# Two directions of edges, one sort moved in among the edge steps, and expert tiles of 256 slots

## The chip, the cores and the metric

The kernel runs on one core of a Trainium2 chip. The core has five engines that run side by side and meet only at semaphores: TensorE (PE, matmuls and transposes; its weight loads are listed as PEld), VectorE (DVE), ScalarE (ACT), GpSimd (POOL) and SyncE (SP), which only issues DMAs. The metric is the device time in microseconds of one execution; lower is better.

## The reference, cut to what matters

A graph attention layer in two directions over 200,000 edges and 6,250 nodes of 256 values (4 heads of 64), and behind it a mixture of 8 experts, of which each node takes two.

```python
def _gat_dir(x, src, dst, W, a_src, a_dst, b):
    h = (x @ W).reshape(N, H, C)
    es = jnp.sum(h * a_src, axis=-1)
    ed = jnp.sum(h * a_dst, axis=-1)
    e = jax.nn.leaky_relu(es[src] + ed[dst], SLOPE)
    emax = jax.ops.segment_max(e, dst, num_segments=N)
    p = jnp.exp(e - emax[dst])
    denom = jax.ops.segment_sum(p, dst, num_segments=N)
    alpha = p / denom[dst]
    out = jax.ops.segment_sum(alpha[:, :, None] * h[src], dst, num_segments=N)
    return out.reshape(N, H * C) + b
...
out_s2d = _gat_dir(x, src, dst, W1, a_src1, a_dst1, b1)
out_d2s = _gat_dir(x, dst, src, W2, a_src2, a_dst2, b2)
x = x + 0.5 * out_s2d + 0.5 * out_d2s          # x was normalised for the two calls
...
h = gelu(einsum('end,edh->enh', xe, W1) + b1)   # 8 experts, 256 -> 1024
y = einsum('enh,ehd->end', h, W2) + b2          # 1024 -> 256, two experts a node, weighted
```

## The kernel before, in words

The stages run one behind the other, each in a block of its own, and every engine waits at the end of a block.

**sort_edges.** Each edge becomes one 32-bit key (block of 128 target nodes, target in the block, source row). The 128 x 2048 keys of a direction are sorted by a bitonic network. A *column* is one compare step of the network over all keys: two DVE instructions, L177 with the minimum and L178 with the maximum, each over 1024 pairs a partition (L188 and L189, or L182 and L183, where signs are turned too). Columns alternate between two tiles `keys`. 15 times a direction (the *sides*) the keys are turned, that is transposed: PE transposes 128 x 128 pieces into PSUM (L292) and ACT copies them to a third tile, `kept` (L276). A last piece unpacks the sorted keys into `src_row`, `target` and `item_acc` (L419 to L431). The loop `for r in range(DIRS)` does this for direction 0 and then for direction 1; L347 to L355 pack a direction's keys, L370 to L380 its filling.

**node_tables** computes the rows `h_table` of both directions.

**edge_sums** takes the sorted edges of both directions in items of 128 edges, 1616 items a direction, 4 items a *step*, so 808 steps, of which the first 404 belong to direction 0. Of a step, POOL issues four indirect gathers (L749, one an item, into a ring `rows` of 8 steps); ACT makes the 0/1 matrix `hot` (L777, L781), copies the turned one (L765), takes the exponentials (L769, L772) and copies the indices for the gathers eight steps ahead (L759); PE turns `hot` into a PSUM tile, two of them in turn (L812), looks up the target's logit (L822) and makes the four sums (L836); DVE adds the logits (L853, L861, L867), weighs the gathered rows (L874) and adds each of the four sums to its accumulator (L890). `loop` writes out the first and the last 8 steps and runs the others in a hardware loop of 8 steps. The order on each engine is that of the code.

**combine** routes the nodes; **experts** takes the routed rows in tiles of `TILE` = 384 slots, 40 tiles whatever the input. Of a tile PE does `hps` (L1347, two inputs of 128 into 8 blocks of 128 hidden units), the transposes of the next tile's rows (L1337) and `yps` (L1359); SP loads rows (L1307) and the 1 MB of each weight matrix (L1310, L1313) one tile ahead, into two buffers. A last stage, "back", gathers each node's two results with POOL's indirect DMAs (L1433), and DVE adds them (L1448).

## Time and profile before

| what | value |
|---|---|
| median of 3 runs | 6612.95 us (6612.94 to 6614.34) |
| the profiled execution | 6623.71 us, its span 6621.6 us |
| busy share of the span | PE 67%, DVE 59%, POOL 50%, ACT 42% |
| sort, both directions | from the start to about 984 us |
| node tables | 984 to about 1171 us |
| edge steps | 1171 to about 5233 us |
| routing | 5233 to about 5618 us |
| experts | 5618 to about 6478 us |
| back | 6478 us to the end |

The page that the profiler's record is condensed to gives the busy time of each engine, the span in 40 slices of 165.5 us, and the costliest groups of instructions, each with what its engine waited for ahead of it. A stage is read from its own slices and rows, since the share over the span mixes stages with different limits.

### The profile page before, as it was taken

The numbers are of one execution on the slowest core, as the hardware profiler recorded it, in microseconds if no ns is written. First come the engines' busy times: TensorE is split into PE (matmuls) and PEld (weight loads), VectorE is DVE, ScalarE is ACT, GpSimd is POOL, SyncE is SP. The second block draws the span as 40 slices with busy tenths as digits, with TensorE's granted clock in tenths as the row PEclk, the third lists the DMA queues.
The fourth block names the chain that finished last, engine by engine and source line by source line (L and its number), as shares of the span: only waits on it lengthen the run. The fifth ranks groups of instructions, "written<-read, shape, count | busy, mean of one in ns | idle before, by whom it ended". The sixth has DMA issues, their size and how long they took to land. (4 is left out here: it accounts for less than half of the span.)

```text
span 6621.6 us, 106333 instructions
## 1 busy us (share of the span) xinstructions
PE 4429.0 (67%) x17791; PEld 3169.3 (48%) x17792; DVE 3925.7 (59%) x8737; ACT 2794.9 (42%) x8293; POOL 3298.9 (50%) x3437
## 2 busy tenths in 40 slices
PE   0110116677878777787778787787877434999991
PEld 0110115455555555555555555555555332777770
DVE  9999985666666666666666666666666682000002
ACT  8100112555555555555555555555555211222220
POOL 0000000677777777777777777777777605000005
PEclk9655557788888888888888888888888655999995
DMA  2000003333333333333433333333333302344343
GB/s 105 0 0 0 0 12 112 97 106 107 106 106 106 106 106 106 106 106 106 106 106 106 106 106 106 106 106 107 106 106 106 99 0 103 127 139 137 129 135 121
DMA packets 273987, 622.92 MB, mean 94 GB/s; under 512 B 58712, under 2 KB 147614, under 8 KB 272920
## 3 DMA queue, kind: packets, MB, share of 16 engines
q0 software_dynamic: 164544, 456.15, 25.3%
q1 hardware_dynamic: 109400, 166.31, 7.4%
q8 instruction: 13, 0.21, 0.0%
q14 instruction: 30, 0.25, 0.0%
HBM read 558.48 MB, written 63.75 MB: 94 GB/s over the span
## 5 line engine op out<-in xcount | busy, mean ns | idle before, releaser
L749 POOL DMA_INDIRECT edges_rows<-h_table,edges_idx x3232 | 3063.8, 948 | 1023.3 <-issue 766.9
L836 PE MATMUL edges_sums<-edges_rows,edges_hot 128*128 128x260 f32 x6464 | 2186.5, 497 | 6.7 <-DVE all_acc L890 2.0
L890 DVE TENSOR_TENSOR all_acc<-all_acc,edges_sums 128x260 f32 x3232 | 1368.7, 423 | 582.2 <-issue 560.7
L836 PEld LDWEIGHTS edges_sums<-edges_rows,edges_hot 128*128 128x128 f32 x6464 | 1486.7, 241 | 304.6 <-DVE all_acc L890 7.2
L822 PE MATMUL edges_found<-all_pieces,edges_hot_t 128*128 x3232 | 597.1, 185 | 672.8 <-issue 390.2
L777 ACT ACTIVATE edges_away<-all_row_bf,edges_less_target 128x128 bf16<-128x128 bf16 x3232 | 1019.7, 386 | 1.1 <-DVE edges_less_target L893 1.1
L874 DVE TENSOR_TENSOR edges_rows<-edges_rows,edges_weight 128x1024 f32<-128x1024 f32 x808 | 980.8, 1214 | 7.6 <-ACT edges_weight L772 0.3
L769 ACT ACTIVATE edges_rows<-edges_z_edge 128x16 f32<-128x16 f32 x808 | 174.3, 216 | 1778.3 <-DVE edges_z_edge L867 1778.3
L822 PEld LDWEIGHTS edges_found<-all_pieces,edges_hot_t 128*128 128x128 bf16 x3232 | 312.9, 97 | 1065.3 <-issue 1055.1
L812 PE MATMUL edges_turned_hot<-all_ident,edges_hot 128*128 128x128 f32 x3232 | 609.5, 320 | 191.9 <-ACT edges_hot L781 191.8
L812 PEld LDWEIGHTS edges_turned_hot<-all_ident,edges_hot 128*128 128x128 f32 x3232 | 467.1, 168 | 464.5 <-ACT edges_hot L781 337.0
L861 DVE TENSOR_TENSOR edges_branch<-edges_rows,edges_logit 128x32 f32<-128x32 f32 x808 | 155.4, 192 | 871.1 <-DMA edges_rows<-h_table,edges_idx 871.0
L292 PE MATMUL sort_turned_keys<-all_ident,sort_keys 128*128 128x128 f32 x480 | 106.9, 414 | 768.1 <-DVE sort_keys L178 762.4
L781 ACT ACTIVATE edges_hot<-edges_away,all_ones 128x512 f32<-128x512 bf16 x808 | 583.1, 722 | 26.2
L524 POOL PARTITION_ALL_REDUCE nodes_bound<-nodes_tops x1 | 0.4, 399 | 1127.5 <-DVE nodes_tops L586 1127.5
L1433 POOL DMA_INDIRECT all_acc<-result_rows,all_slot x98 | 97.7, 997 | 907.3 <-PEq L1423 877.7
L1409 DVE COPY all_acc<-ffn_yps 128x256 f32<-128x256 f32 x120 | 51.0, 425 | 778.6 <-PE ffn_yps L1359 778.6
L292 PEld LDWEIGHTS sort_turned_keys<-all_ident,sort_keys 128*128 128x128 f32 x480 | 95.9, 222 | 778.8 <-DVE sort_keys L178 772.0
L765 ACT CAST edges_hot_t<-edges_turned_hot 128x512 bf16<-128x512 f32 x808 | 465.6, 576 | 2.9 <-PE edges_turned_hot L812 2.9
L1384 ACT ACTIVATE ffn_hid<-ffn_hps,ffn_vec 128x384 f32<-128x384 f32 x320 | 186.0, 581 | 606.3 <-PE ffn_hps L1347 606.3
L1347 PE MATMUL ffn_hps<-ffn_xe,ffn_w 128*128 128x384 f32 x1280 | 421.0, 487 | 3.3 <-DMA ffn_w<-in_L_ffn_W 3.3
L1359 PE MATMUL ffn_yps<-ffn_w,ffn_hid 128*128 128x256 f32 x1920 | 421.0, 379 | 0.0
(206 smaller groups left out, 3641.8 us busy)
## 6 DMA issues: line engine op xcount, KB each, us to landing
ffn_w<-in_L_ffn_W SPq DMA_DIRECT2D x80, 1024.0 KB, 7.4
edges_rows<-h_table,edges_idx POOLq DMA_INDIRECT x3232
slot_rows<-sort_zeros SPq DMA_DIRECT2D x8, 1920.0 KB, 24.0
ffn_xs<-slot_rows SPq DMA_DIRECT2D x40, 384.0 KB, 3.4
result_rows<-all_acc SPq DMA_DIRECT2D x40, 384.0 KB, 3.0
h_table<-all_acc SPq DMA_DIRECT2D x14, 910.0 KB, 5.6
mix_u_all<-in_x SPq DMA_DIRECT2D x1, 6144.0 KB, 21.0
all_acc<-in_x SPq DMA_DIRECT2D x6, 896.0 KB, 10.9
```

The costliest lines, as they stand in the source:

```text
L292: last = nc.tensor.transpose(turned[:, cols], of[:, cols], k.ident[:])
L749: nc.gpsimd.indirect_dma_start(out=rows[:, u, j, :], out_offset=None, in_=table, in_offset=bass.IndirectOffsetOnAxis(ap=idx[:, u, j:j + 1] ...
L765: nc.scalar.copy(hot_t[:, u % 2], turned[u % 2][:]).then_inc(turned_read, 1)
L777: last = nc.scalar.activation(away[:, u % 2, j, :], k.row_bf[:], ACT.Abs, bias=less_target[:, bass.ds(n * J + j, 1)])
L781: nc.scalar.activation(hot[:, u % R], away[:, u % 2], ACT.Relu, bias=k.ones[:, 0:1], scale=-1.0).then_inc(hot_made, 1)
L812: last = nc.tensor.transpose(turned[u % 2][:, j, :], hot[:, u % R, j, :], k.ident[:])
L822: last = nc.tensor.matmul(found[:, j].rearrange("p v t -> p (v t)"), hot_t[:, u % 2, j, :], k.pieces[:, bass.ds(acc, 1), :, :].rearrange(" ...
L836: nc.tensor.matmul(sums[j][:], hot[:, u % R, j, :], rows[:, u, j, :], start=True, stop=True).then_inc(summed, 1)
L874: v.tensor_tensor(h, h, weight[:].unsqueeze(3).to_broadcast([P, J, HEADS, C]), ALU.mult).then_inc(weighed, 1)
L890: v.tensor_tensor(a, a, sums[j][:], ALU.add).then_inc(added, 1)
L1347: last = mm(hps[hb % NH][:], w1s[u][:, kt, hb * P:(hb + 1) * P], xe[:, kt, :], start=kt == 0, stop=kt == 1)
L1359: last = mm(yps[b % 2][:], hid[:, hb, b * P:(b + 1) * P], w2s[u][:, hb, :], start=hb == 0, stop=hb == HB - 1)
```

## The change

Direction 0 is sorted as before (the turned keys go to the free one of the two `keys` tiles instead of `kept`). Of direction 1 only the keys are packed ahead of the edge steps. Its 171 columns are done during the steps of direction 0: `place_columns` lays a half column (the minimum or the maximum alone) behind `weigh` in each step from step 3, two halves in a step whose number is a multiple of 8, and leaves three steps free at each of the 15 sides. It comes to 342 half columns in 330 steps, the last in step 377. At a side PE turns the keys in four banks of 512, two in each of two steps, into one PSUM tile, and ACT copies each to `keys`. The bank of that tile comes from `turned`, of which one is left for `hot`. The first 408 steps are written out on PE, DVE and ACT; POOL keeps its loop. The unpacking of direction 1 takes three steps from step 378. Tiles of the mixing stage are laid over `src_row`, `less_target` and `keys`. Experts' tiles have 256 slots: 56 tiles, two row blocks each.

```diff
-TILE = 3 * P
+TILE = 2 * P
...
+def place_columns(n, end):
...
+    for column in range(len(COLUMNS) + 1):
+        if side < len(SIDE_ENDS) and column == SIDE_ENDS[side]:
+            at = 1 - COLUMNS[column - 1][1]
+            for x in range(4):
+                turned[(n + 1 + x // 2, x % 2)] = [(side, at, x)]
+            n, side = n + 3, side + 1
+        if column < len(COLUMNS):
+            for part in range(2):
+                placed.setdefault((n, 0), []).append((column, part))
+                if part or n % DENSE:
+                    n = n + 1
...
+                dve.wait_ge(half_kept, 2 * SIDES)
+                for _ in unpack(v, steps, k, 0, keys[1 - at], keys[at]):
+                    pass
+                pack_edges(1)
+                pack_filling(1)
...
-        turned = [t.ps(f"turned_hot{i}", [P, J, P]) for i in range(2)]
+        turned = t.ps("turned_hot", [P, J, P])
+        turned_keys = t.ps("turned_more_keys", [P, BANK])
...
+                def keep_bank(n, x):
+
+                    for side, at, x in at_step(TURNED, n, x):
+                        act.wait_ge(bank_turned, 4 * side + x + 1)
+                        nc.scalar.copy(k.keys[1 - at][:, x * BANK:(x + 1) * BANK], turned_keys[:]).then_inc(bank_kept, 1)
+
                 def step(n, u, i):
                     if comes(n + 3):
                         keep_turned(n + 3, u + 3)
+                    keep_bank(n, 0)
                     if comes(n + 2):
                         weights(n + 2, u + 2)
+                    if is_step(n, FIRST - R):
+                        act.wait_ge(k.unpacked, DIRS)
                     if comes(n + 5):
                         make_hot(n + 5, u + 5)
+                    keep_bank(n, 1)
...
                     pe.wait_ge(hot_made, n + 1)
-                    after(pe, turned_read, n - 1)
+                    after(pe, turned_read, n)
...
+                def turn_bank(n, x):
+
+                    for side, at, x in at_step(TURNED, n, x):
+                        pe.wait_ge(compared, 2 * SIDE_ENDS[side])
+                        after(pe, bank_kept, 4 * side + x)
...
+                def sort_some(n):
+
+                    for column, part in at_step(PLACED, n, 0):
+                        bit, at, first, lean, side = COLUMNS[column]
+                        if part == 0:
+                            if side:
+                                dve.wait_ge(bank_kept, 4 * side)
+                            after(dve, compared, 2 * column)
+                        exchange(v, k.keys[1 - at][:], k.keys[at][:], bit, first, lean, (part,)).then_inc(compared, 1)
...
                     if comes(n + 1):
                         weigh(n + 1, u + 1)
+                    sort_some(n)
```

On DVE, inside an edge step, before: from the last piece of the logits (L867) over the fourth sum of a step, the weighing of the next rows and the first sum of the next step.

```order
L867 SCALAR_TENSOR_TENSOR edges_z_edge<-edges_branch 128x16
L890 REGISTER_ALU x2
L890 ISA
L890 TENSOR_TENSOR all_acc<-all_acc,edges_sums 128x260
L874 TENSOR_TENSOR edges_rows<-edges_rows,edges_weight 128x4x256
L732 TENSOR_LOAD all_item_acc
L732 ISA x2
L890 REGISTER_ALU
L890 ISA
L890 TENSOR_TENSOR all_acc<-all_acc,edges_sums 128x260
```

The same place after, in a step of direction 0 (L971, L1012, L978 and L812 are L867, L890, L874 and L732 of before).

```order
L971 SCALAR_TENSOR_TENSOR edges_z_edge<-edges_branch 128x16
L1012 REGISTER_ALU x2
L1012 ISA
L1012 TENSOR_TENSOR all_acc<-all_acc,edges_sums 128x260
L978 TENSOR_TENSOR edges_rows<-edges_rows,edges_weight 128x4x256
L178 TENSOR_TENSOR all_keys<-all_keys 128x1024
L812 TENSOR_LOAD all_item_acc
L812 ISA x2
L1012 REGISTER_ALU
L1012 ISA
L1012 TENSOR_TENSOR all_acc<-all_acc,edges_sums 128x260
```

One instruction over 1024 elements, with both of its inputs in SBUF, now stands between the weighing and the first sum.

On PE, from the last look-up of a step over the sums to the next step's transposes, before.

```order
L822 MATMUL edges_found<-all_pieces,edges_hot_t 128x24
L836 MATMUL edges_sums<-edges_rows,edges_hot 128x260 x4
L812 MATMUL edges_turned_hot<-all_ident,edges_hot 128x128 x4
L732 TENSOR_LOAD all_item_acc
L732 ISA x2
```

The same place after, in one of the 30 steps that turn two banks of keys (L911, L940 and L901 are L822, L836 and L812 of before).

```order
L911 MATMUL edges_found<-all_pieces,edges_hot_t 128x24
L922 MATMUL edges_turned_more_keys<-all_ident,all_keys 128x128 x4
L940 MATMUL edges_sums<-edges_rows,edges_hot 128x260 x2
L922 MATMUL edges_turned_more_keys<-all_ident,all_keys 128x128 x4
L940 MATMUL edges_sums<-edges_rows,edges_hot 128x260 x2
L901 MATMUL edges_turned_hot<-all_ident,edges_hot 128x128 x4
```

Eight transposes came in, four ahead of the sums and four in their middle.

## Rows read from the trace of the kernel before

**Rows 1.** The page: DVE and POOL busy in tenths, 40 slices of the span.

```profile
DVE  9999985666666666666666666666666682000002
...
POOL 0000000677777777777777777777777605000005
```

**Rows 2.** The timeline (start us, us, engine...), DVE, unpacking and packing between the directions.

```profile
493.73 1.53 DVE L419 TENSOR_SCALAR all_src_row<-sort_kept 128x1616 int32<-128x1616 int32 x1 [2.81 <-ACT sort_kept L276]
...
502.14 1.89 DVE L347 TENSOR_SCALAR sort_moved<-sort_ends 125x1600 int32<-125x1600 int32 x2
...
512.72 0.96 DVE L177 TENSOR_TENSOR sort_keys<-sort_keys 128x768 f32<-128x768 f32 x1
```

**Rows 3.** The timeline, DVE, two halves of a column and the sort's end.

```profile
967.03 1.23 DVE L177 TENSOR_TENSOR sort_keys<-sort_keys 128x1024 f32<-128x1024 f32 x1
968.17 1.22 DVE L178 TENSOR_TENSOR sort_keys<-sort_keys 128x1024 f32<-128x1024 f32 x1
...
982.82 0.57 DVE L431 TENSOR_TENSOR all_item_acc<-sort_pair 1x404 int32<-1x404 int32 x1
```

**Rows 4.** Groups of the sort, 0:1010 (mean ns | idle before): a small instruction.

```profile
L380 DVE TENSOR_TENSOR sort_keys<-sort_acc_no_i,sort_filling 128x49 int32<-128x49 int32 x2 | 0.4, 212 | 0.1
```

**Rows 5.** Groups of the edge steps, 1182:5236 (busy us, mean ns | idle before, releasers).

```profile
L749 POOL DMA_INDIRECT edges_rows<-h_table,edges_idx x3225 | 3056.2, 948 | 983.0 <-issue 765.1 <-ACT edges_idx L759 199.1 <-PE edges_sums L836 18.9
```

**Rows 6.** The timeline of one edge step, POOL and DVE.

```profile
3000.80 0.95 POOL L749 DMA_INDIRECT edges_rows<-h_table,edges_idx  x1 [0.30 <-issue]
...
3002.13 0.42 DVE L890 TENSOR_TENSOR all_acc<-all_acc,edges_sums 128x260 f32 x1 [0.20 <-issue]
...
3003.62 0.19 DVE L861 TENSOR_TENSOR edges_branch<-edges_rows,edges_logit 128x32 f32<-128x32 f32 x1 [1.07 <-DMA edges_rows<-h_table,edges_idx]
...
3005.20 1.21 DVE L874 TENSOR_TENSOR edges_rows<-edges_rows,edges_weight 128x1024 f32<-128x1024 f32 x1
...
3005.82 0.95 POOL L749 DMA_INDIRECT edges_rows<-h_table,edges_idx  x1 [0.30 <-issue]
...
3006.33 0.42 DVE L890 TENSOR_TENSOR all_acc<-all_acc,edges_sums 128x260 f32 x1
...
3007.07 0.95 POOL L749 DMA_INDIRECT edges_rows<-h_table,edges_idx  x1 [0.30 <-ACT edges_idx L759]
```

**Rows 7.** The page, DMA issues: the back stage's gathers and their us to landing.

```profile
all_acc<-result_rows,all_slot POOLq DMA_INDIRECT x98, 2.8
```

**Rows 8.** Groups, 5600:6621: DVE's additions of the back stage.

```profile
L1448 DVE SCALAR_TENSOR_TENSOR all_acc<-all_acc,all_share 128x256 f32<-128x256 f32 x98 | 40.0, 478 | 96.4 <-DMA all_acc<-result_rows,all_slot 96.4
```

**Rows 9.** The timeline of the back stage, POOL's gathers beside DVE's additions.

```profile
6501.66 0.95 POOL L1433 DMA_INDIRECT all_acc<-result_rows,all_slot  x1 [0.30 <-issue]
6501.98 2.86 DVE L1448 SCALAR_TENSOR_TENSOR all_acc<-all_acc,all_share 128x256 f32<-128x256 f32 x7 [6.44 <-DMA all_acc<-result_rows,all_slot]
6502.91 1.16 POOL L1433 DMA_INDIRECT all_acc<-result_rows,all_slot  x1 [0.30 <-issue]
6504.38 1.28 POOL L1433 DMA_INDIRECT all_acc<-result_rows,all_slot  x1 [0.30 <-issue]
```

**Rows 10.** The timeline of two edge steps, PE and ACT.

```profile
3003.45 1.14 PE L822 MATMUL edges_found<-all_pieces,edges_hot_t 128*128 x4 [0.87 <-issue]
...
3004.57 3.53 PE L836 MATMUL edges_sums<-edges_rows,edges_hot 128*128 128x260 f32 x8
...
3006.84 0.58 ACT L765 CAST edges_hot_t<-edges_turned_hot 128x512 bf16<-128x512 f32 x1
...
3007.89 0.82 PE L812 MATMUL edges_turned_hot<-all_ident,edges_hot 128*128 128x128 f32 x4
...
3009.48 2.02 PE L836 MATMUL edges_sums<-edges_rows,edges_hot 128*128 128x260 f32 x8
```

**Rows 11.** Stretches 1172:3200 and 5623:6478 (us; busy of PE, PEld, DVE, ACT, POOL; PEclk; DMA share; GB/s).

```profile
1172.00:3200.00 2028.00, 1608.90 (x6458) 1129.10 (x6458) 1288.28 (x3221) 1126.26 (x3645) 1534.34 (x1619) 0.82 0.39 106
...
5623.00:6478.00 855.00, 854.66 (x3434) 632.44 (x3434) 57.31 (x158) 234.12 (x398) 0.00 (x0) 1.00 0.39 132
```

**Rows 12.** The timeline of one experts' tile, PE and SP.

```profile
6008.87 10.48 PE L1347 MATMUL ffn_hps<-ffn_xe,ffn_w 128*128 128x384 f32 x32
...
6012.27 0.38 SPq L1310 DMA_DIRECT2D ffn_w<-in_L_ffn_W  x1
...
6019.19 0.82 PE L1337 MATMUL ffn_turned_x<-all_ident,ffn_xs 128*128 128x128 f32 x6
...
6019.85 10.53 PE L1359 MATMUL ffn_yps<-ffn_w,ffn_hid 128*128 128x256 f32 x48
6030.21 1.13 PE L1347 MATMUL ffn_hps<-ffn_xe,ffn_w 128*128 128x384 f32 x3
```

**Rows 13.** The experts' weights, 6000 to 6060 us: time to landing.

```profile
DMA to landing us min/median/max: 5.7/7.5/9.2
```

More of the change, by code:

```diff
@@ new lines @@
+COLUMNS, SIDE_ENDS = network()
+def place_columns(n, end):
+    placed, turned = {}, {}
+    at, side = 0, 0
+    for column in range(len(COLUMNS) + 1):
[9 more added lines that the diff above has]
+                    n = n + 1
+    assert n + 3 <= end
+    return placed, turned, n
@@ L214, in sort_edges @@
         filling = t.sb("filling", [P, WIDTH], I32)
-        keys = [t.sb(f"keys{i}", [P, WIDTH], F32) for i in range(2)]
-        kept = t.sb("kept", [P, WIDTH], F32)
         bound = t.sb("bound", [EP, NB], F32)
@@ L275, in _ @@
                             cols = slice((2 * x + h) * HALF, (2 * x + h + 1) * HALF)
[L276 removed]
+                            last = nc.scalar.copy(keys[1 - at][:, cols], turned[:, cols])
                         last.then_inc(half_kept, 1)
+                    at = (at + 1 + (WIDE_BITS if n % 2 else n // 2 + 1)) % 2
             @block.tensor
@@ L714, in edge_sums, with is_step, at_step, loop @@
         with nc.Block() as block:
-            def loop(eng, step):
-                for n in range(R):
-                    step(n, n, 0)
-                with eng.Fori(1, STEPS // R - 1) as i:
+            def is_step(n, m):
+                return isinstance(n, int) and n == m
+            def at_step(table, n, x):
+                return table.get((n, x), ()) if isinstance(n, int) else ()
+            def loop(eng, step, alone=R):
+                for n in range(alone):
+                    step(n, n % R, n // R)
+                with eng.Fori(alone // R, STEPS // R - 1) as i:
                     for u in range(R):
@@ L803, in _ @@
                 weights(1, 1)
-                loop(act, step)
+                loop(act, step, ALONE)
             @block.tensor
@@ L843, in _ @@
                 look_up(1, 1)
-                loop(pe, step)
+                loop(pe, step, ALONE)
             @block.vector
```

314 lines of the change are left out of this document (180 added, 134 removed).

## The prediction

> **What bounds the kernel now.** I read the 40 slices first [rows 1]: DVE is the busy engine up to about slice 6, the two sorts, where POOL does nothing; in the edge steps no engine is full, POOL and DVE stand at 7 and 6 tenths. The groups of that stretch and a timeline of one step say what sets its pace [rows 5, 6]: POOL's indirect gathers follow one another every 1.25 us (0.95 busy and 0.30 to the next, of 983 us idle nearly all is such gaps of 0.3), four to a step, so 5.01 us a step, and 3232 of them give 4048 us. DVE waits in each step for a gather to land (1.07 us ahead of L861). So the edge stage is bound by POOL's issue, and DVE has about 1.1 us to spare a step. In the experts PE is busy 854.7 of 855 us with the clock at 1.00, that is 2.4 GHz [rows 11]: bound by PE.
>
> **Part 1, the second sort leaves its place.** Direction 1 takes DVE from 502.14 [rows 2] to 983.39 (982.82 + 0.57) [rows 3], 481.2 us, nothing beside it. What stays is the packing, 512.72 - 502.14 = 10.6 us [rows 2], and ten small instructions for the filling, some 2.4 us (each about 0.21 + 0.03 us, by the row of L380 [rows 4]). Removed: 481.2 - 10.6 - 2.4 = **468 us**, all on the path. Direction 0 keeps its columns; its unpacking changes by under 1 us.
>
> **Part 2, half columns in the steps: DVE's side.** A half costs 968.17 - 967.03 = 1.14 us start to start [rows 3]. DVE's step without waiting: 5.01 less the wait of 1.07, and less the 0.08 by which an instruction starts before the end of the one ahead where nothing holds it (3005.20 + 1.21 against 3006.33 [rows 6]), 3.86 us. With a half: 5.00 us. It just fits under POOL's 5.01, and what does not fit is caught by the ring of 8 steps. The 12 steps with two halves are late by 1.1 us each and are made up for later, in direction 1's steps, which have no sort, if not before. On DVE's side alone the sort would cost nothing.
>
> **Part 3, half columns in the steps: POOL's side.** This is the term that decides. A half column reads both inputs from SBUF; the step's long instruction of before, L874, reads one of its two from PSUM, and beside it a gather keeps its 948 ns [rows 5, 6]. The back stage shows what a DVE instruction with two SBUF inputs does [rows 8, 9]: seven of them in 2.86 us, 0.48 long and so (2.86 - 0.48)/6 = 0.396 us apart. The gather that starts at 6502.91, during the third (6502.77 to 6503.25), takes 1.16 us instead of 0.95; the one at 6504.38, just behind the start of the seventh (6504.36 to 6504.84), takes 1.28; the one at 6501.66, ahead of the first, takes 0.95. Both long ones fit one rule: a gather that starts while such an instruction reads waits until 0.13 us before the instruction's end, once, and isn't held again by the next. The Trainium skill ("SBUF — State Buffer", section "Who interferes with whom") says that a DVE instruction with two SBUF inputs contends with a GpSimd instruction that reads SBUF, and that the later of two contenders is blocked fully, not slowed. By that the edge steps lose the 95 us below; without it they lose some 8 (rival a). The trace agrees, with +0.21 and +0.33 us.
>
> A half column reads for 1.22 - 0.13 = 1.10 us, close to the 1.25 between gathers, so which gather it meets is a matter of phase. The phase is fixed where POOL bounds: L861 starts when a gather has landed, 2.8 us behind its start [rows 7], so the gather of 3000.80 releases L861 at 3003.62, L874 starts at 3005.20, and what follows it at 3006.33 [rows 6]. There the half will stand, from 5.53 to 6.63 us behind the gather that released the step. Gathers start 5.01 and 6.27 behind it (3005.82, 3007.07). The first is clear; the second is held to 6.63, by 0.36 us. That shifts the next step's release by 0.36, whose gather then comes just past the previous half's end and is not held, and so on: the hold d follows d' = 0.36 - d, mean **0.18 us a step**. 330 steps x 0.18 = **59 us**. It is lost on POOL itself, so no ring brings it back. A step becomes 5.19 us against DVE's 5.00.
>
> **Part 4, where the phase slips.** When DVE is late, its step isn't tied to a landing and the halves meet gathers at any phase: a share 1.10/1.25 of them, by 0.55 us in the mean, so 0.48 us a half and a POOL step of 5.49. DVE gains 5.49 - 5.00 = 0.49 a step until it is tied again. Each late microsecond so costs two steps x (0.48 - 0.18) = 0.6 us. The 12 double steps: 12 x 1.1 us late, 8 us. At a side, DVE loses nothing in its three free steps (spare: 3 x 1.15 = 3.5 us), but PE gets 16 transposes in two steps (4 take 0.82 us [rows 10]), and each bank but the first waits for ACT's copy of the one before (0.58 us), which stands behind ACT's wait for DVE in one case and behind the next `hot` in the other. I take 5 to 6 us of delay to the first half column behind a side, 3.5 of it covered, 2 to 3 late: 15 x 2.5 x 0.6 = 23 us. The ring hides DVE's lateness itself. The unpacking (about 9 us of DVE in three steps, by the 502.14 - 493.73 that it takes in the sort [rows 2]) stands where no half follows and is caught by the ring. Sum of parts 3 and 4: 59 + 8 + 23 = 90, rounded up to **95 us** for the first steps and the change of loop. Bounds: nothing, if no gather is ever held; 342 x 1.10 = 376 us, if each half holds a gather for its whole read. I take the low part since the only row with a hold that starts mid-instruction (6502.91) shows the remainder, not the whole. A gain is excluded: no gather is removed.
>
> **Part 5, the single `turned`.** The transposes of `hot` now wait for ACT's copy of the previous ones, 0.58 us later than the matrix (3006.84 + 0.58 [rows 10]). PE's fast step is 0.82 + 0.87 + 1.14 + 2.02 = 4.85 us, and the sums are needed by DVE later than before by the half. Taken at 0; without that cover 0.58 us a step in direction 1's 404 steps only where PE bounds, which the 1.07 us of DVE's spare covers again.
>
> **Part 6, tiles of 256 slots.** A tile is 6030.21 - 6008.87 = 21.34 us, times 40 = 854 us. `yps` takes 6030.21 - 6019.85 = 10.36 us for 48 records of 256 columns, 0.216 each, with the same weight loads as `hps` will have [rows 12]. New tile: 32 x 0.216 for `hps`, 4 x 0.11 for transposes (0.66 for 6), 32 x 0.216 for `yps` = 14.26 us, times 56 = 799 us. Gain **55 us**. Cover: the weights of the next tile but one are issued 3.4 us into a tile (6012.27) and take 5.7 to 9.2 us [rows 13], so they are there after at most 12.6 of 14.26 us. If that fails, each microsecond over costs 56 us.
>
> **Sum**, against the profiled execution: 6623.7 - 468 - 55 + 95 = 6195.7; it stands 10.8 above the median, so 6185 as a median. I say **6185 us**.
>
> **Rivals.**
> (a) *Gathers are not held by a half column.* The two long gathers of the back stage would come from something else, such as its own landings. Then parts 3 and 4 vanish but for some 8 us: 6098. Against: 0.95 returns at once when the additions end [rows 9].
> (b) *The phase never ties*, since DVE's step with a half is a little longer than 5.00 and the ring fills: 342 x 0.48 = 164 us and some 15 for the full ring, 6269; with whole holds 376: 6466. For: the spare of part 2 is 0.01 us, by differences of rows. Against: as soon as POOL is held, its step is longer than DVE's.
> (c) *The sides are serial.* PE, ACT and DVE hand each bank round once a step: 15 x 6 us over what is taken above, 90 us: 6275.
> (d) *The weights bound the experts.* A tile then moves 2.6 MB (2 x 1 MB of weights, rows in and out) in 14.26 us, 180 GB/s where the stretch now shows 132 [rows 11]; at 1 to 2 us over a tile it is 6240 to 6295.
> (e) *Slower than before.* PE's sums take 3.53 us in one step and 2.02 in another [rows 10], and the mean granted clock of the stretch is 0.82, between the levels of 1.2 and 2.4 GHz [rows 11]; I read the long ones as those at 1.2 GHz. If PE's gaps in the longer steps kept it at 1.2 GHz, a step would need 0.82 + 0.87 + 1.14 + 3.53 = 6.4 us: 404 x 1.39 = 562 us for direction 0, 6613 - 523 + 562 = 6652. It decides from a mean step of 6.30 us on (5.01 + 523/404). Against: at 6.4 us PE has no gaps, and in the experts, where it has none, the clock is 1.00.
>
> **How the numbers follow.** Forecast 0.50 (6140 to 6235), (a) 0.12, (b) 0.20, (c) 0.10, (d) 0.04, (e) 0.04. The range of 8 in 10 takes the forecast, (c), the lower half of (b) and (a): 6095 to 6320. A measurement can tell 0.2%, 13 us, from no change. Faster by more: all but (e) and the far end of (b), 0.95; slower 0.04; within 0.2% 0.01.
>
> **What would show it.** The second sort's rows gone from before the node tables and these starting near 516 us. In direction 0's steps: L749's mean over 950 ns, by about 45 ns a gather if the phase ties (0.18 over 4), 120 if it doesn't, 0 by (a), and longest gathers near 2.0 us at most; steps of direction 1 still at 5.01. DVE's wait ahead of its L861 small but not gone in the steps with a half. In the experts a tile of 14.3 us without waits for weights. The forecast is wrong if a step of direction 0 takes over 5.4 us in the mean, or if DVE, not POOL, has no idle time there.

## The result, and the profile after

| | before | after | forecast |
|---|---|---|---|
| median, us | 6613.65 (4 runs, 6612.94 to 6614.93) | 6142.45 (4 runs, 6140.84 to 6143.52) | 6185 (6095 to 6320) |
| ratio, 95% interval | | 0.9287 [0.9271, 0.9303] | |
| profiled execution, its span | 6623.71, 6621.6 | 6143.52, 6141.7 | |

The change takes 471 us off, 7.1%. By the medians it is 42.5 us faster than the forecast of 6185. Against the profiled execution the forecast was 6195.7; it took 6143.5, 52 us less. The two differ because the profiled execution of before stands 10.1 us above the median of before, and that of after 1.1 us above its own, so the stage differences below add up to 479.9 us and not to 471. All the stages below are in microseconds from the start of the span, read as the first or last instruction of the stage in the timelines.

| mark | before | after | difference | forecast for this stage |
|---|---|---|---|---|
| node tables start | 984.0 | 517.0 | -467.0 | -468 |
| first gather of the edge steps | 1172.5 | 707.0 | -465.5 | 0 more |
| direction 0's 1616 gathers | 2025.0 | 2072.3 | +47.3 | +95 |
| direction 1's 1616 gathers | 2022.8 | 2018.2 | -4.6 | 0 |
| first turn of the experts' rows | 5618.3 | 5194.8 | -423.5 | |
| the end of the last `yps` | 6477.8 | 5998.9 | -478.9 | -55 more |
| end | 6621.6 | 6141.7 | -479.9 | |

Everything but one row came out within 2 us of its term (direction 1 within 5). That one row is the sort's price in the edge steps, half of what was forecast. Part of the two edge rows isn't the sort's doing: the gathers that nothing holds take 948 ns in the trace of before and 945 ns in that of after, in both directions, which is 4 to 5 us a direction (more on this under the experiments).

The page of after, three of its slice lines (tenths in 40 slices of 153.5 us), which answer to [rows 1]:

```profile
DVE  9996688887777787776666666666666781000002
...
POOL 0000377777777777777777777777777405000006
PEclk9656788888888888888888888888888655999995
```

DVE is full for three slices instead of six; then, beside POOL's 7, it stands at 7 and 8 through direction 0 and at 6 in direction 1. TensorE's granted clock stands at 8 tenths in the edge steps, as before.

The timeline of after, DVE (start us, us, engine...): the last instruction of direction 1's filling and the first of the node tables.

```profile
516.14 0.21 DVE L451 TENSOR_TENSOR all_keys<-sort_acc_no_i,sort_filling 128x49 int32<-128x49 int32 x1
516.99 0.27 DVE L600 MEMSET all_acc<- 128x256 f32 x1 [0.64 <-PEq L331]
```

The groups of after (busy us, mean ns | idle before it, releasers): POOL's gathers in direction 0 (707 to 2779), those in direction 1 (2779 to 4797), and DVE's half columns and its `add_source` (L965, L861 of before) in direction 0. [Rows 5] has the gathers of before.

```profile
L829 POOL DMA_INDIRECT edges_rows<-h_table,edges_idx x1616 | 1560.4, 966 | 550.0 <-issue 421.5 <-PE edges_sums L940 75.9 <-ACT edges_idx L839 52.6
...
L829 POOL DMA_INDIRECT edges_rows<-h_table,edges_idx x1615 | 1526.3, 945 | 491.8 <-issue 381.9 <-ACT edges_idx L839 96.8 <-PE edges_sums L940 13.1
...
L178 DVE TENSOR_TENSOR all_keys<-all_keys 128x1024 f32<-128x1024 f32 x308 | 377.2, 1227 | 6.6 <-ACT all_keys L868 6.6
...
L965 DVE TENSOR_TENSOR edges_branch<-edges_rows,edges_logit 128x32 f32<-128x32 f32 x403 | 74.5, 185 | 1.2 <-DMA edges_rows<-h_table,edges_idx 0.6
```

Two things are new. POOL is busy 1560.4 us in direction 0, where 1616 gathers of 948 ns would be 1532, 28 us more (32.5 us of holds, since the gathers that are not held take 945 ns here). And its idle time is 550.0, where the gaps of 0.30 alone make 493 (the group is also charged the 38 us ahead of the first gather): it waits some 20 us. The last line speaks against Part 3: DVE waits 0.6 us for landings in the whole of direction 0, not 1.07 a step, and the forecast wanted that wait "small but not gone". DVE is hardly ever tied to a landing there.

The experts' stage: windows (us, busy of PE, PEld, DVE, ACT, POOL, granted clock, DMA share, GB/s), then two starts of `hps` a tile apart, then the weights on the page (count, KB, us to landing).

```profile
5195.00:5999.00 804.00, 800.70 (x3808) 704.16 (x3808) 56.54 (x167) 270.35 (x561) 0.00 (x0) 1.00 0.55 182
```

```profile
5400.56 7.07 PE L1470 MATMUL ffn_hps<-ffn_xe,ffn_w 128*128 128x256 f32 x32
...
5414.82 1.46 PE L1470 MATMUL ffn_hps<-ffn_xe,ffn_w 128*128 128x256 f32 x6
```

```profile
ffn_w<-in_L_ffn_W SPq DMA_DIRECT2D x112, 1024.0 KB, 7.3
```

A tile is 14.26 us, as worked out in Part 6 (14.25 in the median of all starts); PE stays full at the high clock while the stretch moves 182 GB/s (180 were forecast).

### The profile page after: what moved, and what is told of

Its sections match the earlier page's. It is cut to its first block and busy times, and to the rows that moved or that the text cites. A ratio compares the mean times of both kernels' runs of the same rounds, so it can differ in the third digit from the quotient of the medians.

```text
span 6141.7 us, 101200 instructions
## 1 busy us (share of the span) xinstructions
PE 4262.2 (69%) x18159; PEld 3173.6 (52%) x18160; DVE 3858.3 (63%) x8485; ACT 2825.0 (46%) x8453; POOL 3322.2 (54%) x3437
## 5 line engine op out<-in xcount | busy, mean ns | idle before, releaser
L940 PE MATMUL edges_sums<-edges_rows,edges_hot 128*128 128x260 f32 x6464 | 2130.4, 486 | 3.7 <-DVE all_acc L1012 1.4
L1012 DVE TENSOR_TENSOR all_acc<-all_acc,edges_sums 128x260 f32 x3232 | 1367.7, 423 | 682.9 <-issue 531.9
L940 PEld LDWEIGHTS edges_sums<-edges_rows,edges_hot 128*128 128x128 f32 x6464 | 1459.5, 237 | 277.7 <-DVE all_acc L1012 3.6
L857 ACT ACTIVATE edges_away<-all_row_bf,all_less_target 128x128 bf16<-128x128 bf16 x3232 | 1019.8, 386 | 0.0
L911 PE MATMUL edges_found<-all_pieces,edges_hot_t 128*128 x3232 | 581.4, 185 | 618.2 <-issue 331.3
L978 DVE TENSOR_TENSOR edges_rows<-edges_rows,edges_weight 128x1024 f32<-128x1024 f32 x808 | 980.1, 1213 | 3.2 <-ACT edges_weight L852 0.3
L911 PEld LDWEIGHTS edges_found<-all_pieces,edges_hot_t 128*128 128x128 bf16 x3232 | 311.1, 97 | 991.1 <-issue 980.5
L901 PE MATMUL edges_turned_hot<-all_ident,edges_hot 128*128 128x128 f32 x3232 | 584.8, 311 | 304.1 <-ACT edges_hot_t L845 260.9
L178 DVE TENSOR_TENSOR all_keys<-all_keys 128x1024 f32<-128x1024 f32 (+2 forms) x744 | 736.5, 1020 | 12.6 <-ACT all_keys L868 6.6
L901 PEld LDWEIGHTS edges_turned_hot<-all_ident,edges_hot 128*128 128x128 f32 x3232 | 446.7, 164 | 568.6 <-ACT edges_hot L861 403.3
L861 ACT ACTIVATE edges_hot<-edges_away,all_ones 128x512 f32<-128x512 bf16 x808 | 583.3, 722 | 26.2
L1507 ACT ACTIVATE ffn_hid<-ffn_hps,ffn_vec 128x256 f32<-128x256 f32 x448 | 212.0, 473 | 524.8 <-PE ffn_hps L1470 524.8
L965 DVE TENSOR_TENSOR edges_branch<-edges_rows,edges_logit 128x32 f32<-128x32 f32 x808 | 152.3, 188 | 432.9 <-DMA edges_rows<-h_table,edges_idx 432.2
L1470 PE MATMUL ffn_hps<-ffn_xe,ffn_w 128*128 128x256 f32 x1792 | 397.8, 380 | 3.2 <-DMA ffn_w<-in_L_ffn_W 3.2
L1482 PE MATMUL ffn_yps<-ffn_w,ffn_hid 128*128 128x256 f32 x1792 | 396.0, 379 | 0.0
L1470 PEld LDWEIGHTS ffn_hps<-ffn_xe,ffn_w 128*128 128x128 f32 x1792 | 341.7, 191 | 50.4 <-issue 3.6
```

The source lines that it names most:

```text
L178: last = v.tensor_tensor(got, ends[0], ends[1], picks[part])
L857: last = nc.scalar.activation(away[:, u % 2, j, :], k.row_bf[:], ACT.Abs, bias=k.less_target[:, bass.ds(n * J + j, 1)])
L861: nc.scalar.activation(hot[:, u % R], away[:, u % 2], ACT.Relu, bias=k.ones[:, 0:1], scale=-1.0).then_inc(hot_made, 1)
L901: last = nc.tensor.transpose(turned[:, j, :], hot[:, u % R, j, :], k.ident[:])
L911: last = nc.tensor.matmul(found[:, j].rearrange("p v t -> p (v t)"), hot_t[:, u % 2, j, :], k.pieces[:, bass.ds(acc, 1), :, :].rearrange(" ...
L940: nc.tensor.matmul(sums[j][:], hot[:, u % R, j, :], rows[:, u, j, :], start=True, stop=True).then_inc(summed, 1)
```

## The experiments

All of them start from the changed kernel. "Direction 0" is the time from its first gather to direction 1's first; "held" sums what its gathers take over 949 ns, for those over 960 ns; "ring" sums POOL's gaps beyond 0.305 us, its waits for a step eight steps back: for the sums that free a place among the 8 steps of `rows`, or for the copy of the indices, which ACT makes in that same step. The v and x versions have one execution each in this table, on two chips, where before itself took 6623.5 and 6626.5 us; executions of the changed kernel lay between 6137.7 and 6144.3, its direction 0 between 2068.7 and 2072.3 (after, after_timed, x6_tile384).

| kernel | time us | direction 0 | held | ring |
|---|---|---|---|---|
| before | 6623.7 | 2025.0 | 0 | 0 |
| after | 6143.5 | 2072.3 | 32.5 | 19.7 |
| v1_plain: neither halves nor turns | 6102.4 | 2023.4 | 0.2 | 0.1 |
| v2_halves: halves, no turns | 6115.2 | 2042.9 | 22.3 | 0.1 |
| v3_turns: turns, no halves | 6100.3 | 2023.2 | 0.2 | 0.2 |
| v5_psum: halves with one input in PSUM | 6104.7 | 2025.2 | 0.4 | 0.2 |
| v6_short: halves of 896, not 1024 | 6154.2 | 2075.7 | 50.8 | 0.2 |
| x4_four_free: 4 free steps a side | 6129.1 | 2052.7 | 29.5 | 0.2 |
| x7_no_double: no double steps | 6127.2 | 2057.8 | 25.1 | 12.7 |
| x8_keep_first: x4, ACT's order changed | 6132.1 | 2056.0 | 31.6 | 0.2 |

The columns "held" and "ring" are the safer measure between rows. A gather that nothing holds takes 945 ns in the traces of after, v2_halves and x7_no_double, 947 in v1_plain, v3_turns and x4_four_free, and 948 in before, v5_psum, v6_short and x8_keep_first. It is the same in both directions of a trace, and the same in both traces of the changed kernel and in both of x7_no_double's. So up to 5 us of a difference in direction 0's time can come from this alone. No run shows its cause.

**The parts one by one: v1_plain, v2_halves, v3_turns.** Their common edit puts copies of direction 0's lists in direction 1's place and drops the unpacking and the waits on it:

```diff
                 pack_filling(1)
+                v.tensor_copy(k.src_row[:, ITEMS:], k.src_row[:, 0:ITEMS])
+                v.tensor_copy(k.less_target[:, ITEMS:], k.less_target[:, 0:ITEMS])
+                v.tensor_copy(k.item_acc[0:1, ITEMS // PACK:], k.item_acc[0:1, 0:ITEMS // PACK])
...
     PLACED, TURNED, UNPACK = place_columns(3, FIRST - 10)
+    PLACED, TURNED = {}, {}      # v1_plain; v2_halves empties TURNED alone, v3_turns PLACED alone
```

> Of the changed kernel, the half columns, the turns of direction 1's keys and its unpacking are left out, and direction 1 takes copies of direction 0's lists; the steps stay written out and the single PSUM tile for turned stays. Both theories: direction 0's 404 steps take 2018 to 2025 us (5.00 us a step, as in direction 1), where the changed kernel takes 2072; the whole 6095 to 6105 us. If it stays above 2040, the writing out or the single tile costs something by itself, and both theories are wrong.

> As v1_plain, but the 342 half columns stand in the steps; no turns, no waits for them, no unpacking. Theory 'sides': the half columns by themselves cost almost nothing, since DVE's step with one takes the same 5.00 us as POOL's four gathers and starts its half just behind a gather's start; direction 0 in 2020 to 2035 us, fewer than 30 gathers over 960 ns. Theory 'holds': the 33 us by which gathers are lengthened in the changed kernel come from the half columns and are lost on POOL; direction 0 in 2050 to 2060 us with some 80 gathers over 960 ns. My prediction on record would have 2085 us (0.18 us a step).

> As v1_plain, but the 60 turns of key banks (PE and ACT) stand in the steps; no half columns, no unpacking. Theory 'sides': without half columns DVE has 1.1 us to spare in each step, so what a side delays is made up for before the next; direction 0 in 2018 to 2030 us. Theory 'holds': the same, 2018 to 2025. If it is above 2045, PE's or ACT's own work bounds the steps.

The gathers of direction 0 in v1_plain, v2_halves and v3_turns, in that order (groups, as above; the count differs by a few records that are missing):

```profile
L833 POOL DMA_INDIRECT edges_rows<-h_table,edges_idx x1614 | 1529.0, 947 | 530.1 <-issue 390.4 <-ACT edges_idx L843 122.3 <-PE edges_sums L940 17.4
```

```profile
L833 POOL DMA_INDIRECT edges_rows<-h_table,edges_idx x1616 | 1550.7, 960 | 530.4 <-issue 413.6 <-PE edges_sums L940 60.6 <-ACT edges_idx L843 56.1
```

```profile
L833 POOL DMA_INDIRECT edges_rows<-h_table,edges_idx x1615 | 1529.8, 947 | 530.3 <-issue 402.6 <-ACT edges_idx L843 110.1 <-PE edges_sums L939 17.7
```

v1_plain and v3_turns came out as expected; v2_halves fell between its two theories (2020 to 2035 and 2050 to 2060), with 97 gathers over 960 ns. The halves alone, the 12 double steps among them, cost 2042.9 - 2023.4 = 19.5 us, all of it in the gathers' own time (1550.7 against 1529.0), none in idle time; by the sum of the holds it is 22.3. The turns alone cost nothing. The whole change costs 48.9, so 29.4 us more: 19.6 of idle time (550.0 against 530.4) and 9.7 of longer gathers (1560.4 against 1550.7). Not all of that comes of the meeting of halves and turns, since these three versions leave out the unpacking too. In after, the gathers behind the last half column, where the unpacking stands, are held for 5.0 us and POOL waits 3.4 us there, 8.4 in all. The meeting of halves and turns is left with some 21.

**Is it the second input in SBUF: v5_psum.** The same halves in the same steps and nearly of the same length (1213 ns), but with the second input in PSUM. Each is one instruction, where v2_halves has 30 of its 342 halves as two instructions over 512 elements.

```diff
-exchange(v, k.keys[1 - at][:], k.keys[at][:], bit, first, lean, (part,)).then_inc(compared, 1)
+v.tensor_tensor(k.keys[1 - at][:, part * 1024:part * 1024 + 1024].rearrange("p (a c) -> p a c", a=2),
+                k.keys[at][:, 0:1024].rearrange("p (a c) -> p a c", a=2),
+                turned_keys[:].unsqueeze(1).to_broadcast([P, 2, BANK]), ALU.min).then_inc(compared, 1)
```

> As v2_halves (direction 1 has copies of direction 0's lists, no turns, no unpacking), but each half column is replaced by one TENSOR_TENSOR over the same 1024 elements whose second input lies in PSUM. DVE's load stays, the second SBUF input goes. Theory 'held by the second SBUF input': no gather over 960 ns in direction 0, which takes 2023 to 2026 us, 17 to 20 less than v2_halves (2042.9), and DVE falls back slowly instead (the landing-to-L861 distance grows). Rival 'DVE's load': the 19.5 us of v2_halves come from DVE's step being longer than 5.01 us, and stay: 2040 to 2045.

The groups of v5_psum, its half columns on DVE and the gathers of direction 0:

```profile
L988 DVE TENSOR_TENSOR all_keys<-all_keys,edges_turned_more_keys 128x1024 f32<-128x1024 f32 x342 | 413.8, 1213 | 0.0
...
L833 POOL DMA_INDIRECT edges_rows<-h_table,edges_idx x1616 | 1532.5, 948 | 530.9 <-issue 416.8 <-PE edges_sums L940 58.5 <-ACT edges_idx L843 55.5
```

DVE has the same work (1213 ns each) and the gathers are back at 948 ns; direction 0 is 17.7 us shorter than in v2_halves. It isn't that the gathers miss the halves in time: in v5_psum 284 gathers start inside a half (50 ns behind its start to 0.13 us ahead of its end), and the longest takes 0.963 us; in v2_halves 96 do, and 95 of them take over 0.960 us. So the holds come from the second SBUF input, not from a lack of DVE time. One part of the expectation missed: DVE didn't fall back, it waited for landings 69 us in all. The Trainium skill ("SBUF — State Buffer", section "Who interferes with whom") says that an instruction with at most one SBUF input, outside the two-port modes, does not contend with GpSimd, and that one with two contends with a GpSimd instruction that reads SBUF; these two runs agree, 948 against 960 ns.

**The phase: v6_short.** Part 3's rule needs DVE tied to a landing, so its step clearly shorter than POOL's. Halves of 896 elements bring that about.

```diff
-exchange(v, k.keys[1 - at][:], k.keys[at][:], bit, first, lean, (part,)).then_inc(compared, 1)
+v.tensor_tensor(k.keys[1 - at][:, part * 1024:part * 1024 + 896], k.keys[at][:, 0:896],
+                k.keys[at][:, 1024:1920], ALU.min).then_inc(compared, 1)
```

> As v2_halves, but each half column is replaced by one TENSOR_TENSOR of two SBUF inputs over 896 elements, some 0.13 us shorter, so that DVE's step (4.88 us) is clearly shorter than POOL's. Theory 'tied to the landing', my step on record: DVE waits for a landing, the half starts 0.5 to 0.6 us behind a gather's start and reads past the next one's: held by some 0.26 us in every second step, 0.13 us a step, direction 0 in 2060 to 2070 us. Rival 'behind the gather': the halves settle in the gap between two gathers' starts and hold fewer of them than in v2_halves: 2025 to 2035 us.

Direction 0's gathers in v6_short (groups), then a step of it (timeline):

```profile
L833 POOL DMA_INDIRECT edges_rows<-h_table,edges_idx x1616 | 1583.1, 980 | 530.8 <-issue 390.2 <-ACT edges_idx L843 93.4 <-PE edges_sums L940 47.3
```

```profile
1302.44 0.95 POOL L833 DMA_INDIRECT edges_rows<-h_table,edges_idx  x1 [0.30 <-issue]
...
1305.31 0.19 DVE L965 TENSOR_TENSOR edges_branch<-edges_rows,edges_logit 128x32 f32<-128x32 f32 x1 [0.38 <-DMA edges_rows<-h_table,edges_idx]
...
1306.80 1.21 DVE L978 TENSOR_TENSOR edges_rows<-edges_rows,edges_weight 128x1024 f32<-128x1024 f32 x1
...
1307.93 1.08 DVE L988 TENSOR_TENSOR all_keys<-all_keys 128x896 f32<-128x896 f32 x1
1308.71 1.13 POOL L833 DMA_INDIRECT edges_rows<-h_table,edges_idx  x1 [0.30 <-issue]
...
1310.14 0.94 POOL L833 DMA_INDIRECT edges_rows<-h_table,edges_idx  x1 [0.31 <-issue]
```

This is the tied phase of Part 3. The gather of 1302.44 lands and releases L965 2.87 us later; the half stands 5.49 us behind it (forecast 5.53); the gather that starts inside the half, 0.78 us in, takes 1.13 us and so ends its hold (1308.71 + 1.13 - 0.95 = 1308.89) 0.12 us ahead of the half's end at 1309.01 (forecast 0.13). 232 gathers are held, 50.8 us in all. That is 0.15 us a step, where the expectation had a hold in every second step, 0.13 us a step and 2060 to 2070 us: the kind is right, the size a little low. The shorter instruction makes direction 0 33 us *longer* than the longer one of v2_halves (2075.7 against 2042.9; 50.8 against 22.3 us of holds), though each step gives DVE 0.14 us back.

With halves of 1024, DVE isn't tied. The timeline of after, DVE and POOL around one hold:

```profile
992.29 1.21 DVE L978 TENSOR_TENSOR edges_rows<-edges_rows,edges_weight 128x1024 f32<-128x1024 f32 x1
993.42 1.25 DVE L178 TENSOR_TENSOR all_keys<-all_keys 128x1024 f32<-128x1024 f32 x1
...
996.51 0.42 DVE L1012 TENSOR_TENSOR all_acc<-all_acc,edges_sums 128x260 f32 x1 [0.62 <-issue]
...
997.64 1.21 DVE L978 TENSOR_TENSOR edges_rows<-edges_rows,edges_weight 128x1024 f32<-128x1024 f32 x1
998.77 1.22 DVE L178 TENSOR_TENSOR all_keys<-all_keys 128x1024 f32<-128x1024 f32 x1
```

```profile
993.41 0.94 POOL L829 DMA_INDIRECT edges_rows<-h_table,edges_idx  x1 [0.30 <-PE edges_sums L940]
994.66 0.95 POOL L829 DMA_INDIRECT edges_rows<-h_table,edges_idx  x1 [0.31 <-issue]
...
998.41 0.95 POOL L829 DMA_INDIRECT edges_rows<-h_table,edges_idx  x1 [0.30 <-PE edges_sums L940]
999.66 1.15 POOL L829 DMA_INDIRECT edges_rows<-h_table,edges_idx  x1 [0.30 <-issue]
```

The half of 993.42 starts with a gather (993.41), the next gather starts 1.24 us in, behind the read: nobody waits. DVE's step is mostly 4.96 to 4.98 us, a little less than POOL's 5.00 to 5.01, and in about one of ten steps 5.3, when the third sum starts late ("issue", 0.62 at 996.51); over steps 4 to 135 its mean is 5.02 (4.98 to 5.04 by eights), with 1.1 us of waits for landings in all. Each such jump moves the half to some 0.36 us behind a gather, the next one then starts 0.89 us in, is held by 0.20, and POOL has moved along with DVE. So the halves sit in the gap between two gathers. Up to the first side there are some 20 holds in 135 steps, many nine steps apart. Over the whole of direction 0, 256 of the 372 half instructions of after start within 0.2 us behind a gather's start, 223 in v2_halves, but 49 of 342 in v6_short; at a random phase it would be one in six. The lock isn't perfect: v2_halves loses 0.03 us a half in the 132 ahead of the first side and 0.09 in the 210 behind it, where the free steps bring DVE back to a landing each time. That the small excess of DVE's mean step keeps the halves in the gap is my reading of the rows; that the phase is what decides is shown by v6_short.

**The sides and the double steps: x4_four_free, x7_no_double, x8_keep_first.** First the places, which the description of the change and the expectations have slightly wrong. `place_columns` puts two halves in a step of a multiple of 8 only if a column's first half falls there. That happens 12 times, from step 168 on; up to that step the edge steps of after and x7_no_double are alike. The last half column is in step 374 in after, 383 in x4_four_free and 386 in x7_no_double (not 377, 387 and 389); the unpacking begins in steps 378, 388 and 390. A side of after, PE, ACT, DVE and POOL (timeline). L922 turns a bank, L868 copies it, L978 is the weighing that begins a step's tail on DVE.

```profile
2130.20 1.21 DVE L978 TENSOR_TENSOR edges_rows<-edges_rows,edges_weight 128x1024 f32<-128x1024 f32 x1
...
2130.47 0.77 PE L922 MATMUL edges_turned_more_keys<-all_ident,all_keys 128*128 128x128 f32 x4
...
2132.77 1.06 PE L922 MATMUL edges_turned_more_keys<-all_ident,all_keys 128*128 128x128 f32 x4
...
2135.95 1.21 DVE L978 TENSOR_TENSOR edges_rows<-edges_rows,edges_weight 128x1024 f32<-128x1024 f32 x1
...
2137.51 0.56 ACT L868 COPY all_keys<-edges_turned_more_keys 128x512 f32<-128x512 f32 x1
...
2138.22 1.09 PE L922 MATMUL edges_turned_more_keys<-all_ident,all_keys 128*128 128x128 f32 x4 [2.74 <-ACT all_keys L868]
...
2143.41 1.22 DVE L978 TENSOR_TENSOR edges_rows<-edges_rows,edges_weight 128x1024 f32<-128x1024 f32 x1
...
2144.98 0.56 ACT L868 COPY all_keys<-edges_turned_more_keys 128x512 f32<-128x512 f32 x1
...
2145.57 1.23 DVE L178 TENSOR_TENSOR all_keys<-all_keys 128x1024 f32<-128x1024 f32 x1 [0.94 <-ACT all_keys L868]
2146.51 1.11 POOL L829 DMA_INDIRECT edges_rows<-h_table,edges_idx  x1 [2.22 <-ACT edges_idx L839]
```

The second bank is turned by 2133.8 and copied only at 2137.51, since ACT's order puts the exponentials, which wait for DVE, and the next `hot` ahead of that copy; PE's third turn, with the sums queued behind it, waits 2.74 us for that copy. DVE waits for those sums, so its steps are 5.75 and 7.46 us long where it has no sort at all. On top comes 0.94 us for the last copy. DVE falls behind from side to side: from the start of a step's last gather to L965 it is 3.6 us in step 125, 9.8 in step 150 and 20.0 in step 200. Then the ring is full, and POOL waits (2.22 us at 2146.51).

```diff
-DENSE = 8
+DENSE = 15        # x7_no_double: 1000, and the line with n + 3 as it was
...
-            n, side = n + 3, side + 1
+            n, side = n + 4, side + 1
...
-    PLACED, TURNED, UNPACK = place_columns(3, FIRST - 10)
+    PLACED, TURNED, UNPACK = place_columns(3, FIRST - 6)
```

x8_keep_first is x4_four_free with `keep_bank(n, 1)` moved ahead of `make_hot(n + 5, u + 5)` on ACT.

> The whole changed kernel, but four steps are free of half columns at each side instead of three, and a double step every 15 instead of every 8 (17 double steps instead of 12, the last half column in step 387). Theory 'sides': DVE is now late by some 3.8 us at each of the 15 sides; a fourth free step takes 1.15 us off each (17 us) and the five more double steps add 5.5, so direction 0 loses 10 to 15 us less: 2057 to 2062 us, the whole 6128 to 6134. Theory 'holds': no change, 2070 to 2075.

> The whole changed kernel with three free steps at a side, but no double steps (one half column in each of 342 steps, the last in step 389). By the parts seen so far (direction 0: 2023.4 without sort, 32.9 of held gathers and some 16 of full ring in the changed kernel): DVE is late by 12 x 1.1 = 13 us less, which takes most of the ring's share; the holds stay. 2055 to 2062 us for direction 0, the whole 6128 to 6134.

> x4_four_free (6129.1 us, direction 0 2052.7), and in the 30 steps with banks ACT copies the second bank ahead of the next hot instead of behind it. If the chain of PE and ACT at the sides still makes DVE late, this takes up to 2 us a side off it, and the slips of phase with it: 2045 to 2050 us, the whole 6121 to 6126. If four free steps cover the chain already: the same, within 2 us.

With four free steps the ring's waits are gone (0.2 for 19.7), and direction 0 is 19.6 us shorter than in after, more than the 10 to 15 expected; the held time is 29.5, for 32.5. Theory 'holds' falls. Without double steps it is 14.5 us shorter, inside the range expected, by both: 7.0 less of waits and 7.4 less of holds. No run has four free steps and no double steps; they would need one step more than there are. ACT's order made no gain (2056.0 against 2052.7, within the scatter of single executions): a miss of the 2045 to 2050 expected. It did bring DVE forward: behind the first side its L965 stands 3 to 5 us behind the last gather instead of 8 to 15, and DVE waited 22.4 us for landings instead of 0.2. But in x4_four_free POOL no longer waited for DVE, so that was worth nothing, and the holds remained (31.6 against 29.5). What a double step does to a gather when the phase is bad, in after (DVE, then POOL, timeline):

```profile
2288.66 2.35 DVE L178 TENSOR_TENSOR all_keys<-all_keys 128x1024 f32<-128x1024 f32 x2
```

```profile
2289.83 2.00 POOL L829 DMA_INDIRECT edges_rows<-h_table,edges_idx  x1 [0.30 <-issue]
```

The gather starts with the second half, 32 ns behind it, and is held for the whole read, 1.05 us.

**The tiles alone: x6_tile384.**

```diff
-TILE = 2 * P
+TILE = 3 * P
```

> The changed kernel with the experts' tiles put back to 384 slots, 40 tiles, and nothing else changed. Theory: the tiles' 55 us are a matter of the experts' stage alone. A tile is 21.34 us again and the stage 55 us longer; up to the experts' first turn the kernel is as the changed one (5194.8 us from the span's start). Time 6143.5 + 55 = 6198 to 6200 us. Rival: the tiles of the mixing stage laid over the sort's tiles, or the clock (0.98 instead of 1.00 in the experts' stretch), have a part in the difference; then the stage is not 855 us but some 10 us off it, and the time is outside 6190 to 6207.

6195.44 us, span 6193.6. The experts' stretch of x6_tile384 (windows, columns as above):

```profile
5195.00:6050.00 855.00, 854.36 (x3432) 632.35 (x3433) 57.03 (x157) 234.01 (x399) 0.00 (x0) 1.00 0.40 133
```

From the first turn of rows to the end of the last `yps` it is 5191.0 to 6050.7, 859.7 us, where after has 804.1 and before 859.5. So the tiles are worth 55.6 us by themselves. The total is 3 us under what was expected since this execution's direction 0 took 2068.7, not 2072.3.

**A version faster than the change: x9_no_double_timed.** The kernel of x7_no_double, timed five times beside the changed kernel on one chip.

> The kernel of x7_no_double again, one half column a step at most, no step with two, the last half in step 389, now timed in rounds. Its single look gave 6127.2 us against 6143.5 for the changed kernel. Theory (double steps cost both the second half's hold and lateness at the next side): 6127 within 3 us, 0.25% under the changed kernel run beside it. Rival: the 16 us are the scatter between executions; then the two are within 5 us of each other.

> The changed kernel itself, unchanged, in the same rounds as x9_no_double_timed, so that the two can be compared on one chip. Both theories expect 6140 to 6145 us.

| kernel | median us (5 runs) | range | ratio to before (6616.49) |
|---|---|---|---|
| x9_no_double_timed | 6127.34 | 6124.94 to 6128.94 | 0.9261 [0.9248, 0.9274] |
| after_timed | 6142.07 | 6137.71 to 6144.34 | 0.9282 [0.9269, 0.9294] |

Direction 0's gathers in x9_no_double_timed (groups):

```profile
L829 POOL DMA_INDIRECT edges_rows<-h_table,edges_idx x1616 | 1549.7, 959 | 543.4 <-issue 422.2 <-PE edges_sums L940 74.2 <-ACT edges_idx L839 47.0
```

Against after's 1560.4 and 550.0, busy and idle are 10.7 and 6.6 us less. The ranges of the two kernels don't meet: one half a step and no doubles is 14.7 us, 0.24%, faster than the change as made, as expected. It has room for that, since the last half then stands in step 386 and the unpacking, in steps 390 to 392, still ends before direction 1 begins. x4_four_free, with one execution of 6129.1 us, wasn't timed beside it; its holds and waits are fewer (29.7 us, against 35.0 here and 37.8 in x7_no_double).

## Why the prediction was right, and where it was off

The median, 6142.45, lies 2.5 us inside the lower end of the forecast's own range, 6140 to 6235. Most of its terms were near, and the one that it named as deciding, the holds, was three times too large; that the number still fell into that range is partly luck.

- **Part 1, the sort leaves: right.** -467.0 against -468; the filling's last instruction is over at 516.35, the node tables start at 516.99.
- **Part 2, DVE's side: right in substance.** A step with a half is 4.96 to 4.98 us in most steps and 5.02 in the mean, against 5.00. v5_psum shows that DVE's load alone costs at most 1.8 us in 342 halves (2025.2 against 2023.4).
- **Part 3, holds: this step failed.** "The phase is fixed where POOL bounds: L861 starts when a gather has landed". The law of a single hold was right to 0.01 us, and the tied phase exists (v6_short, at 0.15 us a step where the same rule gave 0.13). But with the spare of 0.01 us that Part 2 itself worked out, DVE isn't tied: in after its step is 5.02 us in the mean against POOL's 5.00 without holds. The halves settle in the gap between gathers. Part 3 and the double steps of Part 4 were put at 59 + 8 = 67 us; v2_halves, which has both, lost 22.3 us by holds. The sign that went with it failed too: a gather takes 966 ns in the mean of direction 0, 18 more than before, where 45 more were forecast.
- **Part 4, slips: the sides near in size, the account of them wrong.** 23 us were forecast for the sides; what after loses up to the last half beyond v2_halves is some 21. "The ring hides DVE's lateness itself" was wrong: POOL waited 19.7 us, 16.3 of them up to the last half. The step had counted two to three late microseconds a side with every one made up before the next side; the rows show the lateness adding up. That the sizes agree is luck. No run has halves and turns without double steps and without the unpacking, so the price of a double step by itself isn't known; taking them all out of the whole kernel gave 14.5 us in the two single executions and 14.7 in the timed medians, more than the 8 forecast.
- **Part 4, the unpacking: put at nothing, "caught by the ring"; it cost 8.4 us.** Gathers beside and behind it are held for 5.0 us, one of them for 2.58, and POOL waits 3.4 us there. The longest gather takes 3.53 us so, where 2.0 at most were forecast.
- **Part 5, the single `turned`: right, 0.** v1_plain has it and nothing else of the sort, and its direction 0 takes 2023.4 against 2025.0.
- **Part 6, the tiles: right.** 55.6 against 55.
- **The sum.** Of the 52 us between 6195.7 and 6143.5, 44.7 are the holds of Part 3 with the double steps (67 against 22.3) and 5 the rounding up to 95; the unpacking takes back 8.4, and the sides give 1.5 (23 against 21.5 by holds and waits). Some 9.4 more are the gathers of 945 ns instead of 948, 4.8 in direction 0 and 4.6 in direction 1. The rest is under 1 us.

**Rivals.** (a), no holds, fell: v2_halves against v5_psum. (b) had the right condition, a DVE step a little over POOL's, and the wrong price: it took the phase as random, 0.48 us a half, while the rows show most halves kept in the gap, and 22.3 us for 342 halves, 0.07 each. (c) is real in kind, as the side above shows, but its 90 us over Part 4 didn't come. (d) fell, 182 GB/s with PE full. (e) fell: the granted clock in direction 0's steps was 0.81 to 0.83, at 0.82 before.

Left open: why a gather that nothing holds takes 945 ns in some traces and 947 or 948 in others, and whether that goes with the kernel or with the execution. Direction 1's 4.6 us are this and nothing of its own, since direction 0 of the same trace has it too. Open too is what makes the profiled execution of before 10.1 us longer than its median, since no other execution of it was traced.

## What to carry to other kernels

Work moved under a neighbour's stage is priced by what it does to the engine that sets the pace: here DVE had the time, and what the sort cost was holds and waits on POOL. Where two engines run with periods within 1% of each other, work out which is the longer before fixing a phase, and leave both answers in the range; making one instruction shorter can cost more than it gives (1024 to 896 elements: +33 us in direction 0). And a hand-over between three engines needs slack behind it before the next one comes: a fourth free step at each side took away the waits on the full ring (19.7 us to 0.2) even with more double steps, and leaving out the double steps took away a part of them (to 12.7).

## What the runs showed of the hardware beyond that

- The hold beside half columns follows a sharp law. In v2_halves, v6_short and after, every gather that started from 50 ns behind a half's start (1024 or 896 elements) to 0.13 us ahead of its end was held, until 0.127 to 0.136 us ahead of that end in the median of each group of starts. Of the 51 that started within the first 50 ns, 50 were not held (the other is that of 2289.83). Of the 860 that were already under way when a half started none took over 0.958 us. DVE's own instruction was at most 1.285 us long, for 1.22 in the median. The Trainium skill ("SBUF — State Buffer", section "Who interferes with whom") calls the shared port pair an exclusive lock and has it, of DVE in its two-port modes, that whoever issues first gets the pair for the whole instruction. For two SBUF inputs the runs agree for DVE up to those 0.13 us; when the gather was first, the half was hardly longer, so they show no such lock in the other direction.
- It isn't so for one long case, the unpacking (timeline of after, POOL and DVE):

```profile
2673.32 3.53 POOL L829 DMA_INDIRECT edges_rows<-h_table,edges_idx  x1 [0.30 <-issue]
2673.82 1.56 DVE L267 TENSOR_SCALAR all_src_row<-all_keys 128x1616 int32<-128x1616 int32 x1 [0.95 <-ACT all_keys L868]
2675.21 1.53 DVE L268 TENSOR_SCALAR all_keys<-all_keys 128x1616 int32<-128x1616 int32 x1
2676.78 1.00 DVE L270 TENSOR_SCALAR all_less_target<-all_keys 128x1616 f32<-128x1616 int32 x1
2677.15 1.45 POOL L829 DMA_INDIRECT edges_rows<-h_table,edges_idx  x1 [0.30 <-issue]
```

A gather that began 0.5 us ahead of a one-input `TENSOR_SCALAR` stood until 2676.85, through two of them back to back, 2.58 us longer than usual. It is no single case: in all seven executions that have the unpacking beside gathers, the gather that met these two instructions took 2.92 to 3.55 us, though it had begun ahead of them in four. So one-input instructions over SBUF can hold gathers too, in this form at least, and catch one under way. All gathers held beside the unpacking make 5.0 us in after; no run took it apart.
